# One attention stage: operand roles, source of the row sums and bookkeeping of h2 changed

**Profile.** How to read it: one execution, slowest core, us unless ns; L and a number is a source line. 1 busy time by engine, 2 the same in 40 slices (tenths; PEclk the granted TensorE clock), 3 DMA queues, 4 the chain that set the end, 5 groups by cost and what they waited for, 6 DMA issues and landing times.

```text
span 1081.6 us, 19908 instructions
## 1 busy us (share of the span) xinstructions
PE 945.6 (87%) x6628; PEld 645.8 (60%) x6628; DVE 841.4 (78%) x1329; ACT 702.3 (65%) x1131; POOL 201.6 (19%) x222
## 2 busy tenths in 40 slices
PE   4578888888888988888399999999988999589998
PEld 4367777777777777777244444444433444278887
DVE  4867777777777777776367776999978999978885
ACT  1467777777777777776033335888878999733432
POOL 4423333233332323100000000333320000000000
PEclk9699999999999999999599999999989999889999
DMA  6000000000000000000156667888855666656762
GB/s 225 6 6 26 26 26 25 24 24 24 13 15 22 23 25 25 21 21 21 39 184 246 227 244 250 292 288 281 278 194 185 204 191 201 235 207 224 240 235 78
DMA packets 62122, 138.50 MB, mean 128 GB/s; under 512 B 22209, under 2 KB 33793, under 8 KB 61953
## 3 DMA queue, kind: packets, MB, share of 16 engines
q1 hardware_dynamic: 59600, 135.64, 36.8%
q0 software_dynamic: 2048, 2.10, 1.0%
q10 hardware_dynamic: 432, 0.22, 0.1%
HBM read 65.59 MB, written 68.16 MB: 124 GB/s over the span
## 4 chain that ended last, share of the span: by engine, by line
PE 30%; DMA 7%; ACT 4%; DVE 3%; issue 3%; POOL 2%; SPq 1%; DVEq 0%; POOLq 0%; ACTq 0%
PE ps_c L1640 18%; PE ps_c L1294 12%; DMA work<-gate_scratch 6%; POOL work L1388 2%; ACT work L1347 1%; ACT work L1350 1%; DVE big L1426 1%; ACT wgate_hl L1353 1%; DMA work<-level_scratch 1%; SPq L1207 1%; DVE big L1451 0%; DVE xq_hl L1495 0%; DMA work<-work 0%; DMA level_scratch<-work 0%; DVE wgate_hl L1468 0%
## 5 line engine op out<-in xcount | busy, mean ns | idle before, releaser
L1640 PE MATMUL ps_c<-xq_hl,wup_hl 128*128 (+1 forms) x1152 | 257.1, 384 | 9.2 <-DVE amax L1421 4.6
L1640 PEld LDWEIGHTS ps_c<-xq_hl,wup_hl 128*128 128x128 f16 x1152 | 112.3, 99 | 153.1 <-DVE amax L1421 10.5
L759 ACT ACTIVATE lg<-lg,row_max 128x128 f32<-128x128 f32 x512 | 155.8, 390 | 0.2
L647 PEld LDWEIGHTS ps_o<-v_aug,pT 128*128 128x128 f32 x1024 | 127.8, 193 | 23.3 <-ACT pT L770 12.6
L647 PE MATMUL ps_o<-v_aug,pT 128*128 128x33 f32 x1024 | 132.4, 275 | 3.3 <-ACT pT L770 1.1
L1294 PE MATMUL ps_c<-wdown_hl,work 128*128 128x256 f16 x1152 | 127.4, 274 | 7.5 <-DVE work L1502 7.5
L1640 PE MATMUL ps_c<-xq_hl,wgate_hl 128*128 (+1 forms) x576 | 127.2, 385 | 7.0 <-DVE xq_hl L1406 7.0
L1294 PEld LDWEIGHTS ps_c<-wdown_hl,work 128*128 128x128 f16 x1152 | 113.4, 99 | 21.5 <-issue 7.8
L624 PE MATMUL ps_probs<-ident,lg 128*128 128x128 f32 x512 | 75.1, 293 | 50.3 <-ACT lg L759 50.3
L1316 ACT COPY big<-ps_c 128x1536 f32<-128x1536 f32 x32 | 46.1, 1440 | 96.6 <-PE ps_c L1640 96.6
L1640 PEld LDWEIGHTS ps_c<-xq_hl,wgate_hl 128*128 128x128 f16 x576 | 57.0, 99 | 77.0 <-DVE xq_hl L1406 7.3
(11 more groups left out here) (189 smaller groups left out, 1535.7 us busy)
## 6 DMA issues: line engine op xcount, KB each, us to landing
gate_scratch<-big SPq DMA_DIRECT2D x32, 768.0 KB, 3.3
work<-gate_scratch SPq DMA_DIRECT2D x32, 768.0 KB, 4.4
level_scratch<-work SPq DMA_DIRECT2D x32, 384.0 KB, 2.6
work<-level_scratch SPq DMA_DIRECT2D x32, 384.0 KB, 3.4
qu_scratch<-work SPq DMA_DIRECT2D x32, 384.0 KB, 2.5
xq_hl<-qu_scratch SPq DMA_DIRECT2D x16, 768.0 KB, 5.6
h_scratch<-big SPq DMA_DIRECT2D x16, 512.0 KB, 2.6
xq_hl<-h_scratch SPq DMA_DIRECT2D x16, 512.0 KB, 6.4
```

Of the source, the lines that this page charges most:

```text
L647: last = pe.matmul(ps_o[:, h * (DV + 1):(h + 1) * (DV + 1)], pT[:, b, q, :], v_aug[:, par if s else 1 - par, (s - 1) % GS, h, :], start=Tr ...
L759: last = act.activation(lg[:, b, q, :], lg[:, b, q, :], ACT.Exp, bias=row_max[:, b, q:q + 1])
L1640: last = pe.matmul(ps[:, f, :], w[:, wh, k, cols], xq[:, xh, k, tok], start=i == 0, stop=i == len(terms) - 1)
```

**Starting point.**

| | before |
|---|---|
| median of 3 runs | 1084.72 us (1081.08 to 1085.91) |
| profiled execution, its own time | 1083.38 us |
| profiled execution, span | 1081.6 us |
| granted TensorE clock, mean | 0.954 |
| busy over the span: PE, DVE, ACT | 945.6, 841.4, 702.3 us |
| busy in 230 to 330 us: PE, DVE, ACT | 87.75, 75.56, 75.96 us |
| busy in the slot 304.50 to 311.64 us: PE, DVE, ACT | 6.41, 6.13, 5.61 us |

**Computes.**

```python
h = emb_weight[hash(x)] @ proj_weight.T * scale             # (64, 128, 256)
# attention: DIM = 256, HEADS = 8, DIM_QK = 64, 32 values per head, on layernorm(h)
q, k = split(x @ W_qk); v = x @ W_v
dots = einsum('bhid,bhjd->bhij', q, k) * SCALE
attn = softmax(dots + bias, axis=-1)                        # bias by clipped distance
out  = einsum('bhij,bhjd->bhid', attn, v)
h = h + (out.reshape(b, n, 256) @ W_out + b_out)            # this is h2
# feed-forward on layernorm(h2); its first step quantises the whole tensor by one scale:
scale = max(abs(layernorm(h2))) / qmax
...
```

**Modification.** The scores take x as the stationary operand and 512 columns of (folded) keys as the moving one, two matmuls in place of eight. The product with the values takes 32 columns of v as the stationary operand, placed in one of four column groups, and the probabilities as the moving one, so its result comes out transposed; it moves from the end of a slot to the next slot, behind the scores. The row sums are accumulated by the exponentials (`accum_out`); VectorE inverts them and spreads them to 32 columns per head, TensorE transposes that, ScalarE copies it out, and VectorE multiplies. The transpose of the normalised output and its split into two float16 terms are gone, and the output projection is done in float32 (two matmuls in place of six). The largest deviation is no longer formed per sequence (an activation and a reduction); per group of four sequences VectorE takes the maximum and the minimum of h2.

```diff
@@ TensorE, slot
-                    for pair in range(HP):
-                        for parity in range(2):
-                            r = slice(parity * ED, (parity + 1) * ED)
-                            last = pe.matmul(ps_s[:, parity, pair * P:(pair + 1) * P], qT[r, par, pair, s * P:(s + 1) * P],
-                                             xT[r, par, s * P:(s + 1) * P], start=True, stop=True)
+                    for parity in range(2):
+                        r = slice(parity * ED, (parity + 1) * ED)
+                        last = pe.matmul(ps_s[:, parity, :], xT[r, par, s * P:(s + 1) * P],
+                                         kT[r, par, :, s * P:(s + 1) * P], start=True, stop=True)
                     last.then_inc(scores, 1)
                 if is_seq(n - 2):
-                    pe.wait_ge(o_normed, n - 1)
-                    wait(pe, h2_done, n - 2)
-                    for k in range(DT):
-                        last = pe.transpose(ps_y[:, k * P:(k + 1) * P], o_s[...], t["ident32"][:, :])
-                    last.then_inc(o_turned, 1)
+                    pe.wait_ge(p_copied, n - 1)
+                    wait(pe, o_normed, n - 2)
+                    pe.wait_ge(widened, n - 1)
+                    mix(s % 2, par if s > 1 else 1 - par, (s - 2) % GS).then_inc(mixed, 1)
...
-                    pe.wait_ge(o_high, n - 1)
-                    pe.wait_ge(o_low, n - 1)
-                    terms = [(k, xh, wh) for k in range(DT) for xh, wh in ((0, 0), (1, 0), (0, 1))]
-                    for i, (k, xh, wh) in enumerate(terms):
-                        last = pe.matmul(ps_y[:, DM:2 * DM], oT_hl[:, s % 2, xh, k * P:(k + 1) * P], a["wo"][:, wh, k, :], ...)
+                    pe.wait_ge(o_normed, n - 1)
+                    wait(pe, h2_done, n - 2)
+                    for k in range(DT):
+                        last = pe.matmul(ps_y[:, 0:DM], oT[:, s % 2, k * P:(k + 1) * P], a["wo"][:, k, :], ...)
                     last.then_inc(projected, 1)
-                if is_seq(n - 1):
-                    pe.wait_ge(p_copied, n)
-                    wait(pe, o_normed, n - 1)
-                    for q in range(H):
-                        if q == H // 2 and front[2]:
-                            front[2]()
-                        h = 2 * (q % HP) + q // HP
-                        last = pe.matmul(ps_o[:, h * (DV + 1):(h + 1) * (DV + 1)], pT[:, b, q, :],
-                                         v_aug[:, par if s else 1 - par, (s - 1) % GS, h, :], start=True, stop=True)
-                    last.then_inc(mixed, 1)
-                elif front[2]:
+                if front[2]:
                     front[2]()
+            def mix(b, vpar, vs):
+                for k in range(DT):
+                    for c in range(HP):
+                        pe.matmul(ps_o[c * DV:(c + 1) * DV, k * P:(k + 1) * P], v[:, vpar, vs, HP * k + c, :],
+                                         pT[:, b, c % 2 * HP + 2 * k + c // 2, :], start=True, stop=True)
+                for k in range(DT):
+                    last = pe.transpose(ps_o[:, (DT + k) * P:(DT + k + 1) * P],
+                                        inv_wide[:, b, k * P:(k + 1) * P], t["ident32"][:, :])
+                return last
@@ ScalarE, slot
-                        last = act.activation(lg[:, b, q, :], lg[:, b, q, :], ACT.Exp, bias=row_max[:, b, q:q + 1])
+                        last = act.activation(lg[:, b, q, :], lg[:, b, q, :], ACT.Exp, bias=row_max[:, b, q:q + 1],
+                                              accum_out=sums[:, b, q:q + 1])
...
-                    act.wait_ge(o_turned, n - 1)
-                    wait(act, projected, n - 3)
-                    act.mul(oT_hl[:, s % 2, 0, :], ps_y[:, 0:DM], SC_O).then_inc(o_high, 1)
+                    act.wait_ge(mixed, n - 1)
+                    wait(act, o_normed, n - 2)
+                    act.copy(inv_T[:, :], ps_o[:, DT * P:2 * DT * P]).then_inc(inv_copied, 1)
...
-                    act.activation(dev[:, s % 2, :], h2[:, n - 4, :], ACT.Identity, bias=mv2[:, s % GS, 0:1],
-                                   scale=-1.0).then_inc(dev_done, 1)
@@ VectorE, slot
-                    dve.scalar_tensor_tensor(h2[:, n - 3, :], ps_y[:, DM:2 * DM], 1.0 / (SC_O * SC_WO), h2[:, n - 3, :], ...)
+                    dve.tensor_tensor(h2[:, n - 3, :], ps_y[:, 0:DM], h2[:, n - 3, :], ALU.add).then_inc(h2_done, 1)
-                    dve.wait_ge(mixed, n - 1)
-                    dve.reciprocal(inv_sum[:, b, :], o_ps[:, :, DV]).then_inc(inverted, 1)
-                    dve.tensor_tensor(o_s[:, b, :, :], o_ps[:, :, 0:DV], inv_sum[...], ALU.mult).then_inc(o_normed, 1)
...
                     dve.tensor_tensor(lg[...], ps_s[:, :, :], a["bias"][...], ALU.add).then_inc(biased, 1)
+                if is_seq(n - 3):
+                    dve.bn_stats(bn2[:, m, :], h2[:, n - 3, :]).then_inc(stats2, 1)
                 if is_seq(n - 2):
-                    dve.wait_ge(o_high, n - 1)
-                    dve.scalar_tensor_tensor(oT_hl[:, b, 1, :], ps_y[:, 0:DM], SC_O, oT_hl[:, b, 0, :], ...)
+                    dve.wait_ge(inv_copied, n - 1)
+                    wait(dve, projected, n - 3)
+                    dve.tensor_tensor(oT[:, b, :], ps_o[:, 0:DT * P], inv_T[:, :], ALU.mult).then_inc(o_normed, 1)
                 if is_seq(n):
                     dve.tensor_reduce(row_max[:, b, :], lg[:, b, :, :], AX_X, ALU.max, negate=True).then_inc(maxed, 1)
...
-                    dve.tensor_reduce(dm4[...], dev[:, (s + 1) % 2, :], AX_X, ALU.max, apply_absolute_value=True)
+                if is_seq(n - 1):
+                    dve.wait_ge(exped, n)
+                    dve.reciprocal(inv_sum[...], sums[:, 1 - b, :]...).then_inc(inverted, 1)
+                    dve.wait_ge(inverted, n)
+                    dve.tensor_copy(inv_wide[:, 1 - b, :]..., inv_sum[:, :].unsqueeze(2).to_broadcast([P, H, DV])).then_inc(widened, 1)
...
                 if is_seq(n - 3) and s == 2:
                     dve.tensor_copy(t["mean_var"][...], mv2[:, :, :]).then_inc(mv_moved, 1)
+                    dve.tensor_reduce(t["h_top"][:, bass.ts(g - 1, GS)], h2[:, bass.ts(g - 1, GS), :], AX_X, ALU.max)
+                if s == 1 and is_seq((g - 2) * GS):
+                    dve.tensor_reduce(t["h_bottom"][:, bass.ts(g - 2, GS)], h2[:, bass.ts(g - 2, GS), :], AX_X, ALU.min)
@@ input_scale, VectorE
-        dve.tensor_tensor(tok[:, :], t["dev_max"][:, :], rstd[:, :], ALU.mult).then_inc(step, 1)
+        dve.tensor_tensor(tok[:, :], t["h_top"][:, :], mean, ALU.subtract).then_inc(near, 1)
+        dve.tensor_tensor(below[:, :], mean, t["h_bottom"][:, :], ALU.subtract).then_inc(near, 1)
+        dve.tensor_tensor(tok[:, :], tok[:, :], below[:, :], ALU.max).then_inc(near, 1)
+        dve.tensor_tensor(tok[:, :], tok[:, :], rstd[:, :], ALU.mult).then_inc(step, 1)
```

More of the change, by code:

```diff
@@ L72, in build @@
         t["rstd"] = sb("rstd2", [P, NSEQ], F32)
-        t["dev_max"] = sb("dev_max", [P, NSEQ], F32)
+        t["h_top"] = sb("h_top", [P, NSEQ], F32)
+        t["h_bottom"] = sb("h_bottom", [P, NSEQ], F32)
         h2 = t["big"][:, 0:NSEQ * DM * 2].bitcast(F32).rearrange("p (n f) -> p n f", f=DM)
@@ L132, in prepare @@
         wv_s = sb("wv_s", [P, DT, DM], F32)
-        wo_s = sb("wo_s", [P, DT, DM], F32)
-        mq = sb("mq", [P, HP, 2, ED], F32)
-        mk = sb("mk", [P, HP, ED], F32)
+        mq = sb("mq", [P, HP, ED], F32)
+        mk = sb("mk", [P, HP, 2, ED], F32)
         conv_s = sb("conv_s", [P, H, 2 * MAXPOS + 1], F32)
@@ L236, in _ @@
             mqk = ps_b[:, :].rearrange("p (c d) -> p c d", d=ED)
-            act.copy(mq[:, :, :, :], mqk[:, 0:HP, :].unsqueeze(2).to_broadcast([P, HP, 2, ED])).then_inc(act_fold, 1)
-            act.copy(mk[:, :, :], mqk[:, HP:2 * HP, :]).then_inc(act_fold, 1)
+            act.copy(mk[:, :, :, :], mqk[:, HP:2 * HP, :].unsqueeze(2).to_broadcast([P, HP, 2, ED])).then_inc(act_fold, 1)
+            act.copy(mq[:, :, :], mqk[:, 0:HP, :]).then_inc(act_fold, 1)
         @block.vector
@@ L286, in _ @@
                                   SC_G * QK_SCALE, None, ALU.mult).then_inc(fold, 1)
-            dve.wait_ge(fold, 6)
+            dve.wait_ge(fold, 4)
             for parity in range(2):
@@ L407, in attention @@
         xT = sb("xT", [P, 2, GT], F32)
-        qT = sb("qT", [P, 2, HP, GT], F32)
-        v_aug = sb("v_aug", [P, 2, GS, H, DV + 1], F32)
+        kT = sb("kT", [P, 2, HP, GT], F32)
+        v = sb("v", [P, 2, GS, H, DV], F32)
         lg = sb("lg", [P, 2, H, P], F32)
@@ L412, in attention @@
         pT = sb("pT", [P, 2, H, P], F32)
-        inv_sum = sb("inv_sum", [P, 2, H], F32)
-        o_s = sb("o_s", [P, 2, H, DV], F32)
-        oT_hl = sb("oT_hl", [P, 2, 2, DT * P], F16)
+        sums = sb("sums", [P, 2, H], F32)
+        inv_sum = sb("inv_sum", [P, H], F32)
+        inv_wide = sb("inv_wide", [P, 2, H * DV], F32)
+        inv_T = sb("inv_T", [P, DT * P], F32)
+        oT = sb("oT", [P, 2, DT * P], F32)
```

(101 more changed lines are left out.)

50 lines of the change are left out of this document (12 added, 38 removed).

**Outcome.** New time over old: 0.9618, so faster.

| | before | after |
|---|---|---|
| median of 4 runs | 1082.90 us (1079.07 to 1085.91) | 1041.95 us (1040.99 to 1042.52) |
| ratio after/before, 95% interval | | 0.9618 [0.9585, 0.9651] |
| profiled execution, its own time / span | 1083.38 / 1081.6 us | 1042.52 / 1040.7 us |
| granted TensorE clock, mean | 0.954 | 0.971 |
| busy in 230 to 330 us: PE, DVE, ACT | 87.75, 75.56, 75.96 us | 78.13, 84.33, 89.07 us |

What follows compares the result with a forecast made beforehand. The prediction took a ScalarE-TensorE ring to bound the attention: about 5.9 us plus 0.9 for sums gives 6.8 us per slot, 0.35 less in 64 slots, a 22 us gain. It forecast 1063 us, range 1038 to 1098.

Steps and rivals of the forecast that it cites:

- 0.35 us per slot: Attention slots, one per sequence: each of 64 gets 0.35 us shorter, a gain of 22 us.
- the read of the sums: Exponentials on ScalarE: reading each accumulated row sum costs about 115 ns, 0.9 us for the eight in a slot.
- a ring of ScalarE and TensorE: Attention slot: steps alternating between ScalarE and TensorE, from one set of exponentials to the next 7.12 us later, bound it.
- the product and the copy of the probabilities out of the ring: Attention slot: product with values moves behind the scores, into TensorE's wait; the probabilities' copy no longer precedes the last front unit.
- the transposes: TensorE's transposes of the probabilities, behind the exponentials in the new ring: priced at 1.14 us.
- the last front unit: TensorE work behind the output projection, whose copy precedes the next exponentials: priced at 0.5 us, its copy at 0.55.
- The rest of the ring: New attention slot without the cost of the sums: exponentials, transposes, front units, output projection and copy take about 5.9 us.
- Below 6.5 us nothing is to be had: Attention slot floor: TensorE's own sum is 6.0 to 6.7 us, VectorE's near 6 with inverse sums late in some slots.
- The steps ahead of the feed-forward layer: Between attention and feed-forward layer: the few added steps cost under 1 us.

**Why the prediction found the way but half the gain.**

The main cause of the measured 41 us is the place of the product of probabilities and values. Before, the last TensorE work that ScalarE needs before it can start the next exponentials stood behind the copy of the probabilities and half the product; after, the product stands behind the scores of the next slot, where TensorE waits for the exponentials anyway. With the product, in its new short form, put back in its old place and nothing else changed the kernel took 1075.8 us in place of 1042.0: 34 us, about 7 of them in slots with TensorE's clock at its lower level. All the rest of the change together is worth the 5 to 7 us by which that kernel is faster than the one before, and in it large terms cancel. The activation that went from the end of ScalarE's slot is worth 27 us (1069.1 us with one like it put back). The sums in the exponentials cost 48 us (993.8 us without them, with constant ones in their place). These three aren't shares that add up to 41: the product put back was already the short one, and in the old place its shortness counts too, since there half of it held up the front unit for 0.36 us in place of 0.91.

What failed is the size of the gain: 0.35 us per slot was forecast, 0.61 came out. At the full clock it is 0.56; the rest is low-clock stretches that became rarer. The main mis-sized term is the read of the sums, 0.92 us per slot in the forecast and 0.74 measured. Step by step:

- *The slot is a ring of ScalarE and TensorE, and no engine's sum of work sets it.* Right. Doubling the product in its new place added 0.44 us of TensorE work to each slot and left the slot at 6.45 us (after: 6.48), while 0.40 us more at the end of ScalarE's slot came back as 0.42 us. By the busy shares alone, TensorE with 87% would have been the engine to relieve. What the runs show is that the place of the work counts: the same short product costs 34 us more in its old place, and four times that product in its new place costs 12 us. The Trainium skill ("Perfetto Trace Analysis", section "Identifying the Most-Contended Engine") warns that TensorE's matmul busy share is no good measure of how close it is to its limit, as pipelined matmuls look smaller in a trace. That reason no run here tests; the runs show only that 78 of 100 us left room, as the share rose to 85 with the product doubled, at no cost. ScalarE alone doesn't set the slot either: after the change it is the busiest engine (89 of 100 us), but with the product put back it had the same work and the slot was 0.46 us longer at the full clock.
- *The change takes the product and the copy of the probabilities out of the ring.* Right for the product: the stretch from the transposes to the last front unit fell from 3.10 to 2.24 us. For the copy it held in three of the four kinds of slot, and by no more than the 0.1 to 0.2 us that ScalarE still waits for the last front unit; in the fourth kind it waits for nothing from this copy on, and the copy stayed in the ring. The prediction didn't look at that second way.
- *The read of a sum costs about 115 ns, 0.9 us for eight.* Mis-sized. The exponentials start 0.385 us apart with the sums and 0.292 us without: 93 ns, 0.74 us for eight. The record of a read lasts 190 ns, but half of it lies under the exponentials around it. The prediction took the distance without sums as 0.305 us (the 2.44 us of eight, divided by eight, though the last one runs out to its end) and worked the read out of a separate one-column activation (202 ns), a bound and no measurement. Over 64 slots this term is off by 11 us.
- *The rest of the ring takes 5.9 us.* Near for the kind of slot that it started from, partly by luck: 6.59 us less 0.74 leaves 5.85, and such slots took 5.86 and 5.83 us without the sums. But two terms were off and nearly cancelled. The transposes were priced at 1.14 us, the time until ScalarE can copy their result; in the new ring the next step is TensorE's own next matmul, which starts 0.93 us behind the first transpose. The last front unit was priced at 0.5 us and took 0.63 until its copy. The mean over all kinds is lower than this slot, before (7.09 us against 7.12) as after (6.53 against 6.59, at the full clock).
- *0.35 us less per slot.* This doesn't follow from the prediction's own sum: 7.12 less 6.8 is 0.32, and 0.30 before rounding, which makes 19 to 20 us over 64 slots in place of 22.
- *Below 6.5 us nothing is to be had, by TensorE's 6.0 to 6.7 us and VectorE's late inverse sums.* Wrong. Without the sums the slot ran at 5.75 us. TensorE's busy time after is 78 of 100 us, 5.1 per slot; the product alone fell from 2.05 to 0.64 us. Late inverse sums do occur (0.53 us of waiting ahead of the product in one slot of four), but inside TensorE's wait for the exponentials.
- *The steps ahead of the feed-forward layer cost under 1 us.* Right: the three added operations take 0.66 us (488.07 to 488.73). But the drain of the attention in front of them got 2.4 us shorter, which wasn't forecast.
- The clock had no term in the forecast. Before, five slots held a stretch at the lower clock and took 8.5 us in place of 7.2; after, of the slots with front units only the first was lengthened, by 0.7 us. That is about 6 of the 41 us. Why the stretches became rarer no run isolates.

In sum the ring was forecast at 6.8 us and came out at 6.48; against 7.09 that is 0.61 us per slot in place of 0.35, 38 us with the 63 slots and 41 with the drain, where 22 were forecast. The time itself lies inside the range given, near its low end; of its distance from the forecast about 6 us are the clock's and 2.4 the drain's, and neither had been reckoned with.

**What to carry to other kernels.**

When several engines each look three quarters busy, follow one engine from a recurring operation to its next occurrence and list what starts each step: work on that ring has its full price, other work none until the wait that it fills is used up, and moving work into another engine's wait can be worth more than making it shorter. Price a step by the distance of starts to what actually comes next in the new order (here 0.93 us), not by the time to its old consumer (1.14 us) or by the length of a record (190 ns for a read that costs 93). Write down the second-longest way too: here it was shorter by only 0.1 to 0.2 us, and in one slot of four it was the ring. How much a place can still take is read from the idle time at the next wait: here 73 us over the 64 slots; with the product doubled 48 were left and the slot hadn't grown, with four times the product 3 were left and it had. And before a gain is put down to the order of the work, the granted clock of the stretches compared has to be looked at: here it made about 6 of the 41 us.

**What the runs showed of the hardware.**

An exponential with a sum leaves two records, the activation (390 ns, as before) and a read of the accumulator. The groups of the two after:

```profile
L742 ACT ACTIVATE lg<-lg,row_max 128x128 f32<-128x128 f32 x512 | 197.4, 390 | 0.1
...
L742 ACT ACTIVATION_READ_ACCUMULATOR lg<-lg,row_max 128x1 f32 x512 | 97.3, 190 | 0.0
```

By the distance of the exponentials' starts (0.385 us with sums, 0.292 without) the read costs 93 ns here, less than the 202 ns of a one-column activation that stands alone.

The product in four column groups: sixteen records of about 280 ns each pass in 0.64 us. Issuing them twice added 0.44 us, and four times brought the product to 1.95 us: about 27 ns per further record of 128 columns. Before, with the probabilities as the stationary operand, sixteen records took 1.08 + 0.97 us, 128 ns per record of 33 columns. The Trainium skill ("TensorEngine Tiling (Array Packing)", section "When to Use Tiling") names this: with 32 columns in the stationary operand four column tiles fit side by side. The trace fits this, with the 16 records in 0.64 us; how many ran at one time it doesn't show, since the ends of matmuls are modelled.

At the end of the attention, where the front units are gone, the granted clock was at the lower of its levels (1.2 GHz). Windows of the kernel before around its last product and an earlier whole product, then a slot at the full clock and one of the same kind with a stretch at the lower clock (length, busy us of PE, PEld, DVE, ACT, POOL, granted clock, DMA share, GB/s):

```profile
513.90:517.50 3.60, 3.55 (x18) 3.41 (x16) 0.44 (x2) 0.28 (x1) 0.00 (x0) 0.50 0.00 0
496.10:498.10 2.00, 1.95 (x18) 1.94 (x18) 0.33 (x2) 2.00 (x7) 0.00 (x0) 1.00 0.36 137
...
225.39:232.59 7.20, 6.00 (x58) 5.18 (x60) 6.40 (x15) 5.11 (x15) 3.79 (x4) 1.00 0.00 0
253.77:262.26 8.49, 7.37 (x58) 6.39 (x60) 6.67 (x16) 5.11 (x15) 4.83 (x5) 0.80 0.00 0
```

The last product took 3.51 us at 0.50, the earlier one 1.94 us at 1.00. After, the last product took 1.06 us, also at a low clock (0.57 in its window), so this one step became 2.45 us shorter. That the whole drain became shorter by as much is chance: from the last sequence's exponentials to this product it takes 1.3 us longer than before (6.32 against 5.07), and behind the product 1.2 us less. The two slots hold the same work, and the one with the stretch is 1.29 us longer; in both TensorE had waited 1.12 us for the exponentials, and behind that wait the clock stayed up in the first and was down for 3.4 us in the second.
